# The first round of a mixture of 64 experts written out, with 20 weight slots and row loads on ACT's queue

**Profiler page.** One profiled execution on the slowest core, in us unless ns is written; L12 is line 12 of the kernel. 1 busy time (PEld: TensorE's weight loads), 2 busy tenths in 40 slices (PEclk: granted clock), 3 DMA queues, 4 the chain that ended last, 5 costly groups with the idle time before them and its releaser, 6 DMA issues.

```text
span 374.5 us, 12891 instructions
## 1 busy us (share of the span) xinstructions
PE 300.1 (80%) x4801; PEld 258.1 (69%) x4801; DVE 250.6 (67%) x728; ACT 205.1 (55%) x447; POOL 259.0 (69%) x404
## 2 busy tenths in 40 slices
PE   8487497999989999973599999579877968797660
PEld 8375376999979999962345878457656756576550
DVE  6985624333332333320999967999999999999941
ACT  2523537345443544440267966778876977788400
POOL 3377779666663666677589266699988988899710
PEclk9758989999998999995899999998996998989695
DMA  7799784288999999506200125600000000000000
GB/s 260 288 349 361 235 284 120 65 253 275 307 285 312 247 321 326 178 23 169 67 0 2 12 21 44 43 7 17 11 9 11 11 10 11 12 11 11 11 11 21
DMA packets 82331, 46.88 MB, mean 125 GB/s; under 512 B 38637, under 2 KB 80148, under 8 KB 82016
## 3 DMA queue, kind: packets, MB, share of 16 engines
q1 hardware_dynamic: 78912, 41.75, 39.7%
q0 software_dynamic: 3072, 4.25, 3.6%
q10 hardware_dynamic: 288, 0.10, 0.2%
HBM read 36.01 MB, written 10.58 MB: 124 GB/s over the span
## 4 chain that ended last, share of the span: by engine, by line
DVE 26%; PE 19%; POOL 16%; issue 15%; DMA 10%; ACT 7%; SPq 3%; POOLq 1%; DVEq 0%; ACTq 0%
PE psum L1228 18%; DVE arena L1145 10%; DVE arena L1153 5%; POOL yt_rows L467 5%; POOL rope L557 5%; DMA yt_rows<-arena 4%; DMA arena<-xs_rows 4%; POOL arena L537 2%; DMA arena<-yt_rows 2%; DVE stats L833 1%; POOL arena L557 1%; DMA x<-in_L_attn_x_dram 1%; POOL arena L542 1%; DVE arena L1163 1%; DVE arena L845 1%
## 5 line engine op out<-in xcount | busy, mean ns | idle before, releaser
L1228 PE MATMUL psum<-arena 128*32 128x36 f32 (+11 forms) x4018 | 223.7, 250 | 26.4 <-DVE arena L1153 10.3
L1228 PEld LDWEIGHTS psum<-arena 128*32 128x32 f32 (+4 forms) x4018 | 200.5, 149 | 44.1 <-issue 20.3
L557 POOL TENSOR_TENSOR rope<-rope,arena 128x64 f32<-128x64 f32 x156 | 82.1, 557 | 14.6 <-DVE arena L1145 13.2
L467 POOL DMA_INDIRECT yt_rows<-arena x64 | 60.3, 942 | 39.2 <-issue 19.6
L951 DVE TENSOR_TENSOR arena<-arena,psum 128x224 f32<-128x224 f32 x64 | 24.9, 389 | 59.1 <-ACT arena L684 51.5
L1145 DVE TENSOR_REDUCE arena<-rope 128x4 f32<-128x64 f32 x156 | 47.5, 358 | 3.6 <-ACT rope L787 3.4
L684 ACT ACTIVATE arena<-psum 128x224 f32<-128x224 f32 x64 | 22.9, 357 | 49.0 <-PE psum L1228 47.0
L787 ACT ACTIVATE rope<-psum 128x512 f32<-128x512 f32 (+4 forms) x52 | 36.4, 700 | 22.0 <-DVE arena L1153 11.6
L1153 DVE STREAM_TRANSPOSE arena<-rope 128x512 f32<-128x512 f32 (+4 forms) x52 | 43.2, 832 | 0.0
L440 POOL DMA_INDIRECT xs_rows<-arena x32 | 31.7, 990 | 15.4 <-issue 14.8
L793 ACT ACTIVATE rope<-rope 128x512 f32<-128x512 f32 (+4 forms) x52 | 38.0, 731 | 5.3 <-POOL rope L557 4.9
(11 more groups left out here) (166 smaller groups left out, 380.6 us busy)
## 6 DMA issues: line engine op xcount, KB each, us to landing
arena<-in_L_ffn_w_dram SPq DMA_DIRECT2D x64, 256.0 KB, 6.1
arena<-in_L_ffn_wo_dram SPq DMA_DIRECT2D x32, 256.0 KB, 6.7
xs_rows<-arena SPq DMA_DIRECT2D x1, 3640.0 KB, 13.7
arena<-xs_rows SPq DMA_DIRECT2D x16, 227.5 KB, 4.4
rope<-in_c_rope_dram SPq DMA_DIRECT2D x1, 2048.0 KB, 8.9
arena<-yt_rows SPq DMA_DIRECT2D x8, 256.0 KB, 5.3
x<-in_L_attn_x_dram SPq DMA_DIRECT2D x4, 256.0 KB, 4.9
yt_rows<-arena POOLq DMA_INDIRECT x64
```

Source lines behind the costliest of these rows:

```text
L467: pool.indirect_dma_start(yt[:, :], bass.IndirectOffsetOnAxis(ap=xg.bitcast(I32)[0:CAP, b, u % QB, D:D + 1], axis=0), ysb[0:CAP, u, :], No ...
L557: pool.tensor_tensor(sl[:, :, lo:hi], sl[:, :, lo:hi], mx[:, s % SR, b, :].unsqueeze(2).to_broadcast([P, HG, hi - lo]), ALU.subtract).then ...
L1228: return pe.matmul(out, lhsT, rhs, start=start, stop=stop, skip_group_check=True)
```

**Old kernel.**

- time, median of 3 runs: 371.47 us (371.21 to 371.48)
- the profiled execution's own time: 376.32 us
- its span in the profile: 374.5 us
- TensorE matmul / weight load busy: 80% / 69%
- VectorE / ScalarE / GpSimd busy: 67% / 55% / 69%
- shares of the chain that ended last: VectorE 26%, TensorE 19%, GpSimd 16%, issue 15%, DMA 10%
- DMA, mean over the span: 125 GB/s

**Reference program.**

```python
x = inputs.reshape(b * s, e)                         # 2048 x 128
gate_logits = jnp.einsum('te,ex->tx', x, gate_kernel)
weights, selected = jax.lax.top_k(gate_logits, TOP_K)          # TOP_K = 2
weights = jax.nn.softmax(weights.astype(jnp.float32), axis=-1)
...
h0 = jax.lax.ragged_dot(sorted_x, w0, group_sizes)   # w0, w1: 64 x 128 x 256
h1 = jax.lax.ragged_dot(sorted_x, w1, group_sizes)
inter = jax.nn.silu(h0) * h1
out_sorted = jax.lax.ragged_dot(inter, wo, group_sizes)        # wo: 64 x 256 x 128
...
out = jnp.einsum('BKE,BK->BE', per_tok.astype(jnp.float32), weights)
```

**Modification.** Round 0 of the experts is written out on every engine in place of the loop, with waits on constants. The slots go from 16 to 20. The row loads of batches 4 to 15 move from SyncE's queue into ScalarE's instruction stream, six experts after the first expert of the batch that used the buffer. The rearrangement of w0, w1 and wo changes: columns are read contiguously, and each wo row of 128 values is a piece of its own. Further rounds keep their loop and their 16 slots.

```diff
+SLOTS = 20
+ROWS_LAG = 6
+def uses(pair, upto=E):
+    return sum(n // 2 % (SLOTS // 2) == pair for n in range(0, upto, 2))
-        w01 = carve([P, U, 2, MLP])
-        wos = carve([P, U, 2, D])
+        w01 = carve([P, SLOTS, 2, MLP])
+        wos = carve([P, SLOTS, 2, D])
-        wo_v = wo.rearrange("e (p c) d -> p e c d", c=2)
+        wo_v = wo.rearrange("e (c p) d -> p e c d", c=2)
 # SyncE
-            for j in range(U // 2):
-                load_weights(2 * j, 2 * j)
+            for e in range(0, SLOTS, 2):
+                load_weights(e, e)
...
-            experts(0)
+            for b in range(XGB):
+                load_rows(b, b)
+            for e in range(SLOTS, E, 2):
+                sp.wait_ge(y_mm, CREDIT + e - SLOTS + 2)
+                load_weights(e % SLOTS, e)
 # GpSimd
-            experts(0)
+            for n in range(E):
+                pool.wait_ge(y_cp, CREDIT + n + 1)
+                pool.indirect_dma_start(
+                    yt[:, :], bass.IndirectOffsetOnAxis(ap=xg.bitcast(I32)[0:CAP, n // QB % XGB, n % QB, D:D + 1], axis=0),
+                    ysb[0:CAP, n % U, :], None, bounds_check=2 * S - 1, oob_is_err=False).then_inc(y_out[n // QB % XGB], 16)
 # ScalarE
-            experts(0)
+            silu(0)
+            silu(1)
+            for n in range(E):
+                if n % QB == ROWS_LAG % QB and XGB <= (n - ROWS_LAG) // QB + XGB < NB:
+                    m = (n - ROWS_LAG) // QB + XGB
+                    act.wait_ge(y_out[m % XGB], 16 * QB * (m // XGB))
+                    act.dma_start(xg[0:CAP, m % XGB, :, :], xs_v[:, m * QB:(m + 1) * QB, :]).then_inc(xg_in[m % XGB], 16)
+                if n + 2 < E:
+                    silu(n + 2)
+                weighted(n)
 # TensorE
-                            w = w01[:, sl, j, :].rearrange("p (m two) -> p m two", two=2)[:, :, c]
+                        w = w01[:, slot, j, c * P:(c + 1) * P]
...
-            experts(0)
+            first_batch(0)
+            keep_warm(6, 3)
+            first_hidden(0)
+            first_hidden(1)
+            for n in range(E):
+                if n % QB == 0 and n // QB + 1 < NB:
+                    first_batch(n // QB + 1)
+                if n + 2 < E:
+                    first_hidden(n + 2)
+                down(n, n % SLOTS)
```

More of the change, by code:

```diff
@@ L282, in recurrent_two_layers @@
         xs_init, scattered, redest, reinit = sem("xs_init"), sem("scattered"), sem("redest"), sem("reinit")
-        w_in = [sem(f"w_in{j}") for j in range(U // 2)]
+        w_in = [sem(f"w_in{j}") for j in range(SLOTS // 2)]
         xg_in = [sem(f"xg_in{b}") for b in range(XGB)]
@@ L677, in _, with silu @@
             act.sem_inc(y_cp, CREDIT)
-            def experts(r):
[L680 to L696, removed]
+            def silu(v, n=None):
+                n = v if n is None else n
+                act.wait_ge(h_mm, CREDIT + n + 1)
+                act.wait_ge(inter_set, CREDIT + n - 1)
+                act.activation(sg[:, v % 2, :, :], psum[:, 2 + v % 4, 0:2 * CAP].rearrange("p (a c) -> p a c", a=2),
+                               ACT.Silu).then_inc(silu_set, 1)
@@ L697, in experts, with weighted @@
+            def weighted(u, n=None):
+                n = u if n is None else n
+                act.wait_ge(y_mm, CREDIT + n + 1)
+                act.activation(ysb[0:CAP, u % U, :], psum[0:CAP, 6 + u % 2, 0:D], ACT.Copy,
+                               scale=xg[0:CAP, u // QB % XGB, u % QB, D + 1:D + 2]).then_inc(y_cp, 1)
+            def experts(r):
+                at = lambda it, v: (v, r * E + it * U + v)
+                silu(*at(0, 0))
+                silu(*at(0, 1))
                 with act.Fori(0, E // U - 1) as it:
@@ L698, in experts @@
                     for u in range(U):
-                        silu(it, u + 2)
-                        weighted(it, u)
+                        silu(*at(it, u + 2))
+                        weighted(*at(it, u))
                 for u in range(U):
                     if u + 2 < U:
-                        silu(E // U - 1, u + 2)
-                    weighted(E // U - 1, u)
-            experts(0)
+                        silu(*at(E // U - 1, u + 2))
+                    weighted(*at(E // U - 1, u))
@@ L937, in _, with rows, gated @@
             dve.sem_inc(inter_set, CREDIT)
-            def experts(r):
[L940 to L957, removed]
+            def rows(b, m=None):
+                m = b if m is None else m
+                dve.wait_ge(xT_mm, CREDIT + m + 1)
+                dve.wait_ge(h_mm, CREDIT + QB * (m - 1))
+                dve.tensor_copy(xT[:, b % 2, :, :], psum[:, b % 2, 0:QB * CAP].rearrange("p (a c) -> p a c", a=QB)
+                                ).then_inc(xT_cp, 1)
+            def gated(v, n=None):
+                n = v if n is None else n
+                dve.wait_ge(silu_set, CREDIT + n + 1)
+                dve.wait_ge(y_mm, CREDIT + n - 3)
+                dve.tensor_tensor(inter[:, v % 4, :, :], sg[:, v % 2, :, :],
+                                  psum[:, 2 + v % 4, 2 * CAP:4 * CAP].rearrange("p (a c) -> p a c", a=2),
+                                  ALU.mult).then_inc(inter_set, 1)
+            def experts(r):
+                batch = lambda it, b: (b, r * NB + it * XGB + b)
+                at = lambda it, v: (v, r * E + it * U + v)
+                rows(*batch(0, 0))
+                gated(*at(0, 0))
+                gated(*at(0, 1))
                 with dve.Fori(0, E // U - 1) as it:
@@ L960, in experts @@
                         if u % QB == 0:
-                            rows(it, u // QB + 1)
-                        gated(it, u + 2)
+                            rows(*batch(it, u // QB + 1))
+                        gated(*at(it, u + 2))
                 for u in range(U):
                     if u % QB == 0 and u // QB + 1 < XGB:
-                        rows(E // U - 1, u // QB + 1)
+                        rows(*batch(E // U - 1, u // QB + 1))
                     if u + 2 < U:
-                        gated(E // U - 1, u + 2)
-            experts(0)
+                        gated(*at(E // U - 1, u + 2))
+            rows(0)
+            gated(0)
+            gated(1)
+            for n in range(E):
+                if n % QB == 0 and n // QB + 1 < NB:
+                    rows(n // QB + 1)
+                if n + 2 < E:
+                    gated(n + 2)
             n = dve.value_load(rounds_i[0:1, 0:1], min_val=1, max_val=MAX_ROUNDS)
@@ L1344, in _, with rows @@
             pe.sem_inc(y_mm, CREDIT)
-            def experts(r):
[L1347 to L1356, removed]
+            def rows(b, m=None):
+                m = b if m is None else m
+                pe.wait_ge(xT_cp, CREDIT + m - 1)
+                for j in range(QB):
+                    ins = pe.transpose(psum[:, b % 2, j * CAP:(j + 1) * CAP], xg[0:CAP, b % XGB, j, 0:D], ident[0:CAP, 0:CAP])
+                ins.then_inc(xT_mm, 1)
@@ new lines, in up, with down @@
+            def up(v, slot, n=None):
+                n = v if n is None else n
+                pe.wait_ge(inter_set, CREDIT + n - 3)
+                for j in range(2):
+                    for c in range(2):
+                        w = w01[:, slot, j, c * P:(c + 1) * P]
+                        ins = mm(psum[:, 2 + v % 4, (2 * j + c) * CAP:(2 * j + c + 1) * CAP], w, xT[:, v // QB % 2, v % QB, :])
+                ins.then_inc(h_mm, 1)
+            def down(u, slot, n=None):
+                n = u if n is None else n
+                pe.wait_ge(inter_set, CREDIT + n + 1)
+                pe.wait_ge(y_cp, CREDIT + n - 1)
+                for c in range(2):
+                    ins = mm(psum[0:CAP, 6 + u % 2, 0:D], inter[:, u % 4, c, :], wos[:, slot, c, :], start=c == 0, stop=c == 1)
+                ins.then_inc(y_mm, 1)
@@ L1358, in hidden, with batch @@
+            def experts(r):
+                def batch(it, b):
+                    pe.wait_ge(xg_in[b % XGB], 16 * (r * (E // U) + it + b // XGB + 1))
+                    rows(b, r * NB + it * XGB + b)
                 def hidden(it, v):
-                    n = r * E + it * U + v
                     sl = v % U
                     if v % 2 == 0:
-                        pe.wait_ge(w_in[sl // 2], 48 * (laps + it + v // U + 1))
+                        pe.wait_ge(w_in[sl // 2], 48 * (uses(sl // 2) + (r - 1) * (E // U) + it + v // U + 1))
@@ L1363, in hidden @@
                     if v % QB == 0:
                         pe.wait_ge(xT_cp, CREDIT + r * NB + it * XGB + v // QB + 1)
-                    pe.wait_ge(inter_set, CREDIT + n - 3)
-                    for j in range(2):
-                        for c in range(2):
-                            w = w01[:, sl, j, :].rearrange("p (m two) -> p m two", two=2)[:, :, c]
-                            ins = mm(psum[:, 2 + v % 4, (2 * j + c) * CAP:(2 * j + c + 1) * CAP], w, xT[:, v // QB % 2, v % QB, :])
-                    ins.then_inc(h_mm, 1)
@@ L1372, in outputs @@
```

(27 more changed lines are left out.)

**Outcome.** Change in run time: +3.2%.

The kernel became slower: 385.22 us, the median of 4 runs (382.86 to 386.13), against 371.48 us for 4 runs of before (371.21 to 376.02). The medians lie 13.7 us apart; the ratio, which goes by all runs, is 1.0315, with a 95% interval of 1.0259 to 1.0371. The profiled execution took 382.86 us, with a span of 381.1 us. The profiled execution of before took 376.32 us, 4.8 us more than the median of its runs, so the two traces differ by 6.6 us where the comparison of the runs gives 11.7 us (3.15% of 371.48).

A forecast was written before the change was run, and what follows sets the result against it. TensorE was taken to set the expert stage's pace until reloaded rows are late. Reload saving -6.4, later start +0.5 and ScalarE stalls +1.8 sum to -4.1 us, giving 367.4 us, range 363.3 to 374.3.

The forecast's parts named there:

- the rows' reload bounds the stage beside TensorE: Expert stage: TensorE sets the pace until a batch of expert rows is late; late reloads make some 6.4 us avoidable.
- the 164.5 us: Expert stage's end at TensorE's pace: work done near 160.5, plus 0.6, 0.9 and 2.47 us for the last scatter's landing.
- ScalarE would stand some 3.8 us at each reload: ScalarE's wait for the scatter: reached 2.9 us after the batch's last weighting, the scatter landing at 0.9 + 5.89 us.
- this would cost TensorE 0.15 us a reload: TensorE's stall from ScalarE's wait: work ahead covers perhaps 2.8 to 3.3 us, leaving 0.15 us at 12 reloads, 1.8 us.
- The counter-case: Scatters land in 5.89 us or more every reload; TensorE loses about 0.9 us twelve times, ending near 376.4; slower had 0.23.
- 6.4 us of the stage could be saved from 371.47 us: Expert stage: last scatter landing about 164.5 us instead of 170.97, by removing the delay in reloading rows; -6.4 us.
- 20 slots cost 0.5 us of start: Before the expert stage: four more weight slots are filled, starting it 0.5 us later.
- the contiguous columns bring nothing: TensorE's weight loads: 196 ns for strided 128 columns against 177 for contiguous 112 is the columns' ratio, so no gain.
- the row load gains by leaving the queue of the weights: Row reload on ACT's queue: no longer behind SyncE's waits and weight loads, after which rows landed in 7.30 us.

**Why the prediction was wrong.**

The main cause of the 11.7 us is the wait that went into ScalarE's instruction stream with the row load. Until the scatter of the batch four back has landed, ScalarE can issue neither that load nor the silu behind it, and TensorE runs dry. With the row load and its wait put back on SyncE's queue the kernel took 1.0122 of the time of before, in place of 1.0315. With a fifth row buffer, which leaves the load where it is and lets its wait find the scatter long landed, it took 372.35 us in place of 385.22 (0.9973 of before), and the 12.7 us that the trace of the changed kernel had lost between batches were 0.0 in the trace of that one.

- **That the rows' reload bounds the stage beside TensorE: right.** Without any wait the last scatter lands at 163.95 us (fifth buffer, 161.78 + 2.17), near the 164.5 us that was worked out for the old pace. That it comes so near is in part luck: over 14 batches the contiguous columns gave back 2.7 us that the prediction had put at nothing.
- **That ScalarE would stand some 3.8 us at each reload: right in size, with luck in the terms.** It stood 2.93 to 4.10 us at the first ten. But the scatters landed in 4.72 and 4.15 us at the first two, not 5.89. At the second reload two things made up for it: the last scatter of the batch started 1.5 us after its weighting (87.14 against 85.61 us), not 0.9, as the weightings held up by the first stall came close together, and ScalarE was at its wait 2.1 us after that weighting, not 2.9.
- **That this would cost TensorE 0.15 us a reload: this step failed.** It cost 1.27 us, 12.7 us over ten batches in place of 1.8 over twelve. The prediction's own numbers (3.8 us, of which 2.8 to 3.3 covered) left 0.5 to 1.0 us; the 0.15 had no row behind it. TensorE's work ahead covered 2.7 us (2.93 us of stall gave 0.25 us of idle time, 3.99 us gave 1.32), and the two last stalls, 2.24 and 1.77 us, cost it nothing. It stops after the first hidden product behind the transposes, because the output product of an earlier expert, next in its order, needs the silu that waits. The counter-case named 0.9 us a reload and was nearer, but its reason, scatters of 5.89 us or more, did not come true, and its 376.4 us were too low, also for the two terms that follow.
- **That 6.4 us of the stage could be saved from 371.47 us: this step failed as well.** Between the batches of the traced execution 4.6 us were lost; the rest of the 6.4 lay in the stage's end, which comes after the last reload: there, for one, the last scatter of before started 2.1 us after the last weighting (168.50 against 166.36 us), not 0.9. And the traced execution took 376.32 us, while the saving seen in it was taken off a median of three runs, 4.8 us lower; 26 later executions of before spread from 370.89 to 378.40 us. With the fifth buffer the kernel took 0.9973 of the time of before (0.9925 to 1.0021): no saving that the runs can tell from zero, though its traced execution, of 368.17 us, had no wait between batches. In what the shorter and the longer executions of one kernel differ was not shown.
- **That 20 slots cost 0.5 us of start: mis-sized.** The first transposes came 1.86 us later than before, and 3.1 us later than with 16 slots and all else as changed. The transfers ahead of the stage ran on until the scatters that fill the row table, of which the last now took 6.14 us (3.46 with 16 slots); TensorE waited 2.88 us for the first rows, and the stretch from 66 to 76 us had a granted clock of 0.83, so a part of it at the lower of the two levels, 1.2 GHz, where before it had 1.00. With 16 slots the first transposes came at 64.78 us, but the time was 384.74 us: the earlier start was worth nothing while the reloads held the stage.
- **That the contiguous columns bring nothing: wrong, and hidden.** They shorten an unhindered batch from 5.865 to 5.675 us, and one 128-column load from 196 to 192 ns. The prediction compared 196 ns with the 177 of a 112-column load and took this for the ratio of their columns; but 196 to 177 is 1.11 and 128 to 112 is 1.14, so that comparison could not show a difference of 2%. With the old arrangement put back the time was the same, 385.37 us; in the traces, longer waits for the scatter take back 1.3 of the 2.7 us.
- **That the row load gains by leaving the queue of the weights: not borne out in the time.** On ScalarE's queue it was issued 0.02 us after the scatter had landed, but it then landed in 5.1 us (median of the twelve reloads), as it did before. With ScalarE's wait moved two experts later the kernel took 379.58 us, no less than the 379.10 us with the load on SyncE's queue. The Trainium skill, Trainium Kernel Development and Optimization, Key Constraints, says that transfers issued from the sync, scalar and GpSimd queues run on the same 16 DMA engines and interleave, so that another issuing engine saves issue time alone; the trace agrees.

Two of these runs part the loss. With ScalarE's wait only moved two experts later, the ratio was 1.0158: ScalarE no longer stood still, but TensorE waited nine times for reloaded rows, 7.7 us in all. With the row loads back on SyncE's queue it was 1.0122, with nine such waits, 5.0 us. So half of the 3.15%, or somewhat more, is the stall of silu. Behind it stands the sequence of scatter, load and transposes, which four buffers leave no room for, whichever engine waits: with the loads on SyncE's queue the stretch from the second to the last transposes took 86.45 us, and before 86.66, though an unhindered batch is 0.19 us shorter. The fifth buffer took both away. Why the kernel without the stall is still 1.2% behind the one before, which has the same four buffers, was not shown. With 16 slots as well, so that the written-out round and the arrangement of the weights are all that tells it from before, the ratio was 1.0118, so the slots are not the reason.

**What to carry to other kernels.**

A transfer that must first wait for something slow belongs on an engine whose next instruction nobody needs soon; before it is put into the stream of an engine on the path, lay out what stands behind the wait in program order, and subtract from the wait only the work that its consumers can really do meanwhile. Where a sequence of write-out, reload and use is longer than its buffers last, another buffer takes the wait away, and moving the wait only chooses who stands. A saving read from a trace is to be taken off the time of the execution that was traced.

**What the runs showed of the hardware.**

- Weight columns that are every other float cost TensorE something: the 48 loads of a batch took 5.54 us strided and 5.34 contiguous, both at a granted clock of 1.00. The Trainium skill, SBUF — State Buffer, in the note on 16-byte lines under "Door 1: The DMA port swizzle", says that two hits in a 16-byte line keep full bandwidth, and that a stride of up to 4 fp32 is free. Every other float hits such a line twice, and the loads here were slower all the same, by 4% for the 48 of a batch and by 2% for one 128-column load (196 against 192 ns); the measurement decides.
- The landing of GpSimd's scatters went with the load on the DMA engines: 2.2 us for the last one of the stage, when the weights had all been loaded, 4.1 us as the median of the changed kernel (277 GB/s from 84 to 153 us), and 5.9 us as that with the fifth buffer, whose middle stretch moved 308 GB/s.
- Writing the round out did not by itself change the pace of the batches: with the old arrangement of the weights a written-out batch took 5.87 us, the looped one 5.86.
